# Parts of queries and keys placed by SBUF-to-SBUF DMAs from two queues, without DRAM, in a two-layer attention kernel

## The chip, the cores and the metric

One Trainium2 chip, all 8 cores. Every core computes the whole of layer 0; in layer 1 each core takes every eighth token (256 of 2048) as queries. The metric is the device time in microseconds of the slowest core.

## The reference

2048 tokens, width 128, 16 heads of 8 elements. What is computed, in order:

```python
# layer 0: softmax attention and a ternary network, both added to x
qkv = layernorm(x) @ Wqkv + bqkv ; q, k, v = split(qkv)
scores = einsum(q, k / sqrt(8)) + causal_mask
out0 = softmax(scores) @ v @ Wout + bout
h = bitlinear(x, w_fc) + gate * (x @ v.T @ fast_b.T @ u.T)
ffn0 = bitlinear(relu(h) ** 2, w_proj)
# layer 1: linear attention with rotated q, k, then softmax attention
# with rotated q, k (halves), causal, then 8 experts, top 2
q = q * cos + rotate_half(q) * sin ; k = k * cos + rotate_half(k) * sin
attn = softmax(where(causal, -inf, q @ k.T / sqrt(8))) @ v @ wo
out = moe(rmsnorm(...), w_router, wg, wu, wd)
```

## The kernel before

Scores need float32 accuracy and are computed in bf16: each query and key is split into three bf16 parts (high, middle, rest), and six products of parts are summed by one matmul that contracts over 48 rows. Row group r of a head's 48 rows (8 rows each, one per element) holds a query part out of (0, 0, 0, 1, 1, 2) and a key part out of (0, 1, 2, 0, 1, 0). Heads are taken in pairs: one head of a pair stands in partitions 0 to 47, the other in 64 to 111. The tiles `queries` (`qs`) and `ks` hold these rows, 2048 columns in chunks of 512.

**Front 0** (`layer0_front`). Tokens are normalised, turned and projected in units, `PROJECTED`: (query or key, chunk) in the order q3, k3, k0, k1, k2, and then, late, q2, q1, q0. For each unit PE projects 128x512 (L362), ACT writes the float32 result to `flat` and its bf16 high part to `parts` (both L195), DVE subtracts (L271), ACT casts the middle part (L200), DVE subtracts again (L275, semaphore `split`). In between ACT moves turned tokens to `cols` (`columns`, L204), which PE's next projections need. ACT's program is an order written by hand. For the three late units DVE does the cast too; their three steps are put between units 14, 28 and 42 of the attention (`between`). `parts` lies in the buffer `a0_probs`, in which the attention's exponentials are written later.

**Placement.** SP waits for `split` of a unit, writes its three parts to DRAM in six-fold order with three DMAs (`write_parts`, L94), and, one unit later for the early ones, reads them back into the 48 rows of each half with two DMAs (`stage_parts`, L102).

**Attention** (`attention`). Four blocks of 512 queries (3, 2, 1, 0) by four groups of four heads make 16 jobs. For each job PE first computes all scores for the row maxima (L863, masks L873), DVE reduces them (L1062); the maxima are turned and SP places them as two more rows of `queries` (L836); then come score products (L922), exponentials on ACT (L991) and products with the values (L944). A planner made the order of all events from assumed costs and arrival times; it is fixed for each layer. PE waits for `q_staged` and `k_staged` of a chunk when it first uses it. For block 3, the first 12 maximum units use keys 3, then come keys 0, 1, 2. ACT's first exponential waits for `probs_free`, that all parts have left the buffer. The network of layer 0 (L955, L961, L1001, L1006) is interleaved.

**Front 1** (`layer1_front`) is alike with five units in the order k3, k2, own queries (256 columns), k1, k0. DVE multiplies by cos and sin (L1504), POOL adds (L1492), ACT casts part 0 (L1417), DVE subtracts (L1514), ACT casts part 1 (L1417), DVE subtracts (L1519). `parts1` has three slots, so the cast of unit 3 waits until the parts of unit 0 have left theirs. Interleaved on ACT are moves of columns (L1410, L1427, L1452), values (L1421) and the linear attention's (L1431, L1435); PE's linear products are L1367. The attention of layer 1 begins when front 1 has ended on PE and DVE.

Of the kernel before, what the change touches and what calls it, by code (L numbers as in the profile page):

```python
# [13 lines left out]
P = 128  # L14
S = 2048
# [25 lines left out]
Q_RUNS = ((0, False, 3), (1, False, 2), (2, False, 1))  # L41
K_RUNS = ((0, True, 3), (0, True, 2), (0, True, 1))
PRODUCTS = sum(count for _, _, count in Q_RUNS)
SCORE_ROWS = PRODUCTS * D
SHIFT_ROWS = 2

STORED, STAGED = 16 * len(Q_RUNS), 16 * 2
# [7 lines left out]
AX = mybir.AxisListType  # L55

# [16 lines left out]
class Core:  # L73
# [11 lines left out]
    def dram(self, name, shape, dt):  # L85
        return self.nc.dram_tensor(name, shape, dt, kind="Internal").ap()
# [18 lines left out]
def layer0_front(core, ps, c, x_chunks, first_weights, others, weights, qs, ks, rows_of, ones, wqkv, bias, bias_v, bout, w_fc,  # L105
                 w_proj, fbT, v, x, xn, cols, tern, m1, values, parts, parts_dram, q_staged, k_staged):
# [28 lines left out]
    stored = [core.sem(f"p0_stored{u}") for u in range(U)]  # L135
# [14 lines left out]

    def sync(sp):
# [12 lines left out]
        def write(u):  # L164
            y, n = PROJECTED[u]
            sp.wait_ge(split, u + 1)
            write_parts(sp, parts_dram[y, :, :, columns_of(n)], parts[:, u], K_RUNS if y else Q_RUNS, stored[u])

        def stage(u):
            y, n = PROJECTED[u]  # L170
            sp.wait_ge(stored[u], STORED)
            stage_parts(sp, rows_of[y], parts_dram[y, :, :, columns_of(n)], n, (k_staged if y else q_staged)[n])

        for u in range(LATE):
            write(u)
            if u:
                stage(u - 1)
        stage(LATE - 1)
        for u in range(LATE, U):
            write(u)  # L180
            stage(u)
        sp.wait_ge(ones_placed, 32)

    def scalar(act):
# [3 lines left out]
        def parts_of(u):  # L188

            y = PROJECTED[u][0]  # L190
            act.wait_ge(mm, u + 1)
            if u >= FR:
                act.wait_ge(rested, u - FR + 1)
            for out, sem in ((flat[:, u % FR, :], moved), (parts[:, u, 0, :], high)):
                act.activation(out, ps[:, 4 + u % 2, :], ACT.Identity, bias=(biask[:] if y else bias[:, 0:1]),  # L195
                               scale=(SM_SCALE if y else 1.0)).then_inc(sem, 1)

        def middle_of(u):
            act.wait_ge(rested, u + 1)
            act.copy(parts[:, u, 1, :], rest[:, u % RR, :]).then_inc(middle, 1)  # L200

# [198 lines left out]
    return programs, tern_made, biased, late, [(sem, STORED) for sem in stored]  # L400
# [338 lines left out]
def attention(nc, core, ps, tag, plan, c, qs, ks, values, masks, wo, base, out, q_staged, k_staged, probs, probs_free=(),  # L739
# [81 lines left out]
    with nc.Block() as block:  # L821
# [20 lines left out]
        def _(pe):  # L842
# [4 lines left out]
            def unit(u):  # L847
# [4 lines left out]
                if kind == "max":  # L852
# [8 lines left out]
                    for m, pr in enumerate(prs):  # L861
                        for b, half in enumerate(halves):
                            ins = pe.matmul(ps[:, bank + b, m * w:(m + 1) * w],  # L863
                                            qs[rows(half, False), cq, 2 * j + pr, i * P:(i + 1) * P],
                                            ks[rows(half, False), 2 * j + pr, kc * CH:kc * CH + w],
# [45 lines left out]
            def scores(k, s):  # L911
# [9 lines left out]
                for m, pr in enumerate(prs):  # L921
                    ins = pe.matmul(bank[:, m, skip:W], ks[rows(half, True), 2 * j + pr, t * P:(t + 1) * P],  # L922
# [318 lines left out]
def layer1_front(core, ps, norms, first_in, sooner_in, sooner, later, qs, rows_of, wl, wf, tables, own_tables, cols, xcols, flat, turn, rest,  # L1241
                 by_token, pick, blocks, heads, ident, x, x_own, values, parts_dram, q_parts_dram, q_staged, k_staged):
# [25 lines left out]
    stored = [core.sem(f"f1_stored{y}") for y in range(2)]  # L1268
# [17 lines left out]

    def sync(sp):
# [4 lines left out]
        def stage(u):  # L1292
            n = UNITS[u]
            sp.wait_ge(stored[u % 2], STORED * (u // 2 + 1))
            if n is None:
                stage_parts(sp, rows_of[0], q_parts_dram, 0, q_staged[0])
            else:
                stage_parts(sp, rows_of[1], parts_dram[1, :, :, chunk(n)], ORDER[n], k_staged[ORDER[n]])

        waiting = []  # L1300
        for u, n in enumerate(UNITS):
            sp.wait_ge(split, u + 1)
            dram = q_parts_dram if n is None else parts_dram[1, :, :, chunk(n)]
            write_parts(sp, dram, parts[:, u % PARTS, :, 0:wide(u)], Q_RUNS if n is None else K_RUNS, stored[u % 2])

            waiting.append(u)
            while len(waiting) > (0 if u == U - 1 else 1):
                stage(waiting.pop(0))
# [98 lines left out]
    def scalar(act):  # L1407
# [366 lines left out]
def build(nc, a, out):  # L1774
    with ExitStack() as outer:
# [7 lines left out]
        ks = core.sb("ks", [P, H // 2, S], BF16)  # L1783
        parts_dram = core.dram("parts", (2, P, PRODUCTS, S), BF16)
        q_parts_dram = core.dram("q_parts", (P, PRODUCTS, OWN), BF16)
# [192 lines left out]
```

## Time and profile before

| | us |
|---|---|
| median of 3 runs | 672.41 (669.13 to 674.72) |
| the profiled execution | 666.58 |
| its slowest core's span (core 1) | 664.9 |
| its fastest core's span (core 4) | 653.2 |
| PE busy | 593.0 (89%) |
| DVE busy | 522.6 (79%) |
| ACT busy | 400.3 (60%) |
| SP's queue and ACT's queue, share of 16 DMA engines | 15.5% and 3.5% |

The profile shows one execution on the slowest core. PE is TensorE, DVE VectorE, ACT ScalarE, POOL GpSimd, SP SyncE; ACTq and SPq are the DMA issues of an engine's instruction stream. A wait is listed before the instruction that waited, with what ended it. The page's chain of work that ended last covers only the expert stage at the end, so timelines are used for the two fronts.

### The profile page before, as it was taken

The page shows a single profiled execution, that of the slowest core. Times are in us where ns is not written, and L with a number is a line of the kernel's source. Part 1 is how long each engine was busy: PE and PEld are TensorE (multiplying, and loading weights), DVE is VectorE, ACT ScalarE, POOL GpSimd, SP SyncE. Part 2 cuts the span into 40 slices and gives each one's busy share as a digit, 9 for nine tenths or more (in the row PEclk, how much of TensorE's full clock was granted, in tenths as well). Part 3 has the DMA queues.
Part 4 walks back from the last instruction along what each step waited for, and adds up shares of the span by engine and source line. Part 5 has one row for each costly group of instructions (what it writes and reads, how often), then busy time and mean ns, then how long its engine had stood idle before and what let it go on. Part 6 is the DMA issues. An engine that isn't in the chain of part 4 may idle for free. (4 is left out here: it accounts for less than half of the span.)

```text
span 664.9 us, 12962 instructions; the slowest of 8 cores (653.2 to 664.9 us)
## 1 busy us (share of the span) xinstructions
PE 593.0 (89%) x4978; PEld 275.0 (41%) x4978; DVE 522.6 (79%) x1068; ACT 400.3 (60%) x911; POOL 122.6 (18%) x167
## 2 busy tenths in 40 slices
PE   3689889999999999999999999988777588988598
PEld 1433343232433242333333344434555125565497
DVE  4868889999999899999999988885475788761444
ACT  2521128988786888798898868774134126646242
POOL 3683330120101010101101111243243100000000
PEclk9868888999999899999999999995688658896699
DMA  5896530000000000000002100000149702041000
GB/s 133 212 243 155 124 63 1 1 2 1 2 1 2 1 2 2 0 2 2 2 1 85 45 2 1 3 2 0 52 109 213 160 1 94 17 152 30 1 1 9
DMA packets 35542, 32.13 MB, mean 48 GB/s; under 512 B 7156, under 2 KB 33924, under 8 KB 35220
## 3 DMA queue, kind: packets, MB, share of 16 engines
q1 hardware_dynamic: 31288, 23.95, 15.5%
q10 hardware_dynamic: 4192, 7.34, 3.5%
q8 instruction: 40, 0.66, 0.4%
q14 instruction: 22, 0.18, 0.1%
HBM read 21.17 MB, written 9.96 MB: 47 GB/s over the span
## 5 line engine op out<-in xcount | busy, mean ns | idle before, releaser
L1062 DVE TENSOR_REDUCE a_part_max<-psum 128x1 f32<-128x512 f32 (+5 forms) x624 | 396.2, 698 | 36.7 <-PE psum L873 17.8
L991 ACT ACTIVATE a_probs<-psum 128x512 f32<-128x512 f32 (+8 forms) x768 | 332.6, 532 | 119.2 <-PE psum L922 66.3
L863 PE MATMUL psum<-ks,queries 48*128 48x512 bf16 (+3 forms) x736 | 195.3, 376 | 19.5 <-DVE a_part_max L1062 12.0
L922 PE MATMUL psum<-queries,ks 50*128 50x512 bf16 (+15 forms) x896 | 177.9, 327 | 6.2 <-DMA queries<-a_max_rows 3.8
L944 PE MATMUL psum<-a_probs,values 128*9 128x512 f32 (+15 forms) x1792 | 177.1, 484 | 4.6 <-POOL a_probs L1025 2.9
L863 PEld LDWEIGHTS psum<-ks,queries 48*128 48x128 bf16 x736 | 52.5, 94 | 168.3 <-DVE a_part_max L1062 142.7
L922 PEld LDWEIGHTS psum<-queries,ks 50*128 50x128 bf16 x896 | 56.5, 95 | 75.1 <-ACT a_probs L991 44.3
L1025 POOL TENSOR_SCALAR_AFFINE_SELECT a_probs<-a_probs 128x512 f32<-128x512 f32 x64 | 40.8, 638 | 216.7 <-ACT a_probs L991 216.5
L944 PEld LDWEIGHTS psum<-a_probs,values 128*9 128x9 f32 x1792 | 30.0, 90 | 48.7 <-issue 30.0
L873 PE MATMUL psum<-future,rows 64*128 64x128 bf16 (+2 forms) x384 | 45.3, 221 | 0.0
L873 PEld LDWEIGHTS psum<-future,rows 64*128 64x128 bf16 x384 | 31.7, 97 | 12.0 <-issue 1.9
L1001 ACT ACTIVATE hidden<-psum 128x512 f32<-128x512 f32 x16 | 9.8, 612 | 24.4 <-PE psum L955 24.4
L1044 POOL TENSOR_TENSOR x<-a_down_out,x 128x128 f32<-128x128 f32 x16 | 7.8, 490 | 89.4 <-ACT a_down_out L1006 89.4
L1038 POOL TENSOR_TENSOR hidden<-hidden 128x512 f32<-128x512 f32 x16 | 16.7, 1043 | 35.5 <-ACT hidden L1001 35.5
L884 PE MATMUL psum<-ident,a_ctx_rows 128*128 128x36 f32 x144 | 21.0, 294 | 1.8 <-ACT a_ctx_rows L1012 1.8
L884 PEld LDWEIGHTS psum<-ident,a_ctx_rows 128*128 128x128 f32 x144 | 19.7, 211 | 6.6 <-issue 4.4
L1698 ACT ACTIVATE moe_silu<-psum 128x256 f32<-128x256 f32 x24 | 9.0, 385 | 21.6 <-PE psum L1679 15.8
L961 PE MATMUL psum<-projT,hidden 128*128 128x128 f32 x128 | 22.0, 324 | 0.0
L955 PE MATMUL psum<-cols,fcT 128*128 128x512 f32 x32 | 20.9, 738 | 0.0
L961 PEld LDWEIGHTS psum<-projT,hidden 128*128 128x128 f32 x128 | 18.6, 224 | 4.5 <-issue 2.7
L1006 ACT COPY a_down_out<-psum 128x128 f32<-128x128 f32 x16 | 4.4, 275 | 26.1 <-PE psum L961 26.0
L1738 DVE TENSOR_TENSOR moe_hidden<-psum,moe_silu 128x256 f32<-128x256 f32 x24 | 10.0, 424 | 12.0 <-ACT moe_silu L1698 12.0
(201 smaller groups left out, 511.9 us busy)
## 6 DMA issues: line engine op xcount, KB each, us to landing
ks<-parts SPq DMA_DIRECT2D x16, 384.0 KB, 7.8
parts<-a_probs SPq DMA_DIRECT2D x8, 384.0 KB, 3.6
queries<-parts SPq DMA_DIRECT2D x8, 384.0 KB, 6.1
parts<-a_probs SPq DMA_DIRECT2D x8, 256.0 KB, 3.9
queries<-in_tables ACTq DMA_DIRECT2D x1, 2048.0 KB, 8.5
parts<-parts SPq DMA_DIRECT2D x4, 384.0 KB, 5.5
gates<-in_wg ACTq DMA_DIRECT2D x1, 1536.0 KB, 6.9
ups<-in_wu ACTq DMA_DIRECT2D x1, 1536.0 KB, 8.1
```

The source lines that it names most:

```text
L863: ins = pe.matmul(ps[:, bank + b, m * w:(m + 1) * w], qs[rows(half, False), cq, 2 * j + pr, i * P:(i + 1) * P], ks[rows(half, False), 2 * ...
L873: ins = pe.matmul(ps[:, bank + b, 0:len(prs) * w].rearrange("p (m w) -> p m w", w=w)[:, :, masked + after:], c["rows64"][these, part], hid ...
L884: ins = pe.matmul(ps[:, bank, i * HR:(i + 1) * HR], ctx_rows[:, n % 2, i * P:(i + 1) * P], heads_of_rows, start=True, stop=True)
L922: ins = pe.matmul(bank[:, m, skip:W], ks[rows(half, True), 2 * j + pr, t * P:(t + 1) * P], qs[rows(half, True), cq, 2 * j + pr, skip:W], s ...
L944: ins = pe.matmul(ps[32 * g:32 * g + D + 1, O0, skip:W], values[:, t, HQ * j + g, :], probs[:, k % RING, g % 2, g // 2, skip:W], start=(t ...
L955: ins = pe.matmul(ps[:, bank_of(b), :], fcT[:, what * P:(what + 1) * P], cols[:, n * CH:(n + 1) * CH], start=True, stop=True)
L961: ins = pe.matmul(ps[:, bank_of(b), 0:P], relu[:, g, what * P:(what + 1) * P], projT[:, g, :], start=(g == 0), stop=(g == G - 1))
L991: act.activation(probs[:, k % RING, half, prs[0]:prs[-1] + 1, skip:W], ps[:, bank_of(b), :].rearrange("p (h q) -> p h q", h=HB)[:, :, skip:W],
L1025: pool.affine_select(out=corner, in_=corner, compare_op=ALU.is_ge, fill=0.0, base=0, pattern=[[0, 2], [0, 2], [1, masked]], channel_multip ...
L1038: pool.tensor_tensor(relu[:, g, :], relu[:, g, :], relu[:, g, :], ALU.mult).then_inc(squared, 1)
L1062: dve.tensor_reduce(part_max[live, b, :, kc].rearrange("p (h m i) -> p h m i", h=2, m=2)[:, halves[0]:halves[-1] + 1, prs[0]:prs[-1] + 1, ...
L1738: dve.tensor_tensor(hidden[:, u % (2 * HC), :], ps[:, u % G, OWN:], silu[:, u % G, :], ALU.mult).then_inc(mixed, 1)
```

## The change

Parts go from their tile straight into the rows of `queries` and `ks`, with one DMA for each half and row group: source 64 partitions x 512 columns of one part (64 KB), destination 8 partitions x (8 head pairs x 512). For this the projection weights, biases and rotary tables are permuted on the host (`SPREAD`), so that the 64 projected rows of one half are ordered by element and then by head pair, and `ks` is laid out by chunk. A unit takes 12 DMAs, six for part 0, four for part 1, two for part 2, each as soon as its part is made. In the early units of front 0 and in all units of front 1, ACT issues those of part 0 and part 1 for half 1, after waiting for its own cast (5 DMAs a unit), and SP the rest (7); for the late units SP issues all 12. The tensors in DRAM, the `stored` semaphores and the read back are gone. The exponentials, and the slots of `parts1`, now wait for the placements themselves.

```diff
-def write_parts(sp, parts_dram, parts, runs, stored):
-    place = 0
-    for part, rising, count in runs:
-        src = parts[:, part:part + count] if rising else parts[:, part:part + 1].to_broadcast([P, count, parts.shape[2]])
-        sp.dma_start(parts_dram[:, place:place + count], src).then_inc(stored, 16)
-        place += count
-def stage_parts(sp, rows_of, parts_dram, chunk, staged):
-    by_half = parts_dram.rearrange("(a b d) r t -> b (d r) a t", b=2, d=D)
-    for half in range(2):
-        sp.dma_start(rows_of(half, slice(64 * half, 64 * half + SCORE_ROWS), chunk), by_half[half]).then_inc(staged, 16)
+PARTS_OF_ROWS = {"q": (0, 0, 0, 1, 1, 2), "k": (0, 1, 2, 0, 1, 0)}
+STAGED = 16 * 2 * len(PARTS_OF_ROWS["q"])
+SPREAD = np.arange(P).reshape(H // 2, 2, D).transpose(1, 2, 0).reshape(P)
+def place_part(queue, operand, rows_of, chunk, part, source, halves, staged):
+    for half in halves:
+        for r, this in enumerate(PARTS_OF_ROWS[operand]):
+            if this == part:
+                row = 64 * half + D * r
+                queue.dma_start(rows_of(slice(row, row + D), chunk).rearrange("d a t -> d (a t)"),
+                                source[64 * half:64 * half + 64]).then_inc(staged, 16)
+BY_SYNC = ((0,), (0,), (0, 1))
...
     def sync(sp):
-        for u in range(LATE):
-            write(u)
-            if u:
-                stage(u - 1)
-        stage(LATE - 1)
-        for u in range(LATE, U):
-            write(u)
-            stage(u)
+        for u in range(U):
+            for part, made in enumerate((high, middle, split)):
+                sp.wait_ge(made, u + 1)
+                send(sp, u, part, BY_SYNC[part] if u < LATE else (0, 1))
...
         def parts_of(u):
...
+            if u < LATE:
+                act.wait_ge(high, u + 1)
+                send(act, u, 0, (1,))
         def middle_of(u):
             act.wait_ge(rested, u + 1)
             act.copy(parts[:, u, 1, :], rest[:, u % RR, :]).then_inc(middle, 1)
+            act.wait_ge(middle, u + 1)
+            send(act, u, 1, (1,))
...
             if u >= PARTS and y == 0:
-                act.wait_ge(stored[(u - PARTS) % 2], STORED * ((u - PARTS) // 2 + 1))
+                act.wait_ge(staged(u - PARTS), STAGED)
             act.copy(parts[:, u % PARTS, y, 0:wide(u)], source[:, u % RING, 0:wide(u)]).then_inc(done, 1)
+            act.wait_ge(done, u + 1)
+            send(act, u, y, (1,))
...
-        ks = core.sb("ks", [P, H // 2, S], BF16)
+        ks = core.sb("ks", [P, NC, H // 2, CH], BF16)
```

## Rows read from the trace of the kernel before

**Rows 1.** The cores' spans and mean granted TensorE clock.

```profile
core 1: 664.9 us, clock 0.894
...
core 4: 653.2 us, clock 0.914
```

**Rows 2.** Stretches: length, each engine's busy us, PEclk, DMA share, GB/s.

```profile
16.00:38.70 22.70, 15.61 (x55) 8.39 (x55) 14.69 (x30) 12.92 (x22) 16.03 (x17) 0.85 0.88 217
...
38.70:75.00 36.30, 32.55 (x129) 13.22 (x129) 31.32 (x52) 5.85 (x12) 19.34 (x17) 0.76 0.73 170
...
100.00:440.00 340.00, 336.41 (x2899) 121.09 (x2898) 316.65 (x596) 283.79 (x626) 41.82 (x66) 0.98 0.02 8
```

**Rows 3.** Timeline of ACT, front 0: start, us, engine, line, what.

```profile
14.65 0.69 ACT L195 ACTIVATE p_flat<-psum,bias 128x512 f32<-128x512 f32 x1 [2.19 <-PE psum L362]
...
15.24 0.68 ACT L195 ACTIVATE a_probs<-psum,bias 128x512 bf16<-128x512 f32 x1
...
23.59 0.62 ACT L200 CAST a_probs<-p_rest 128x512 bf16<-128x512 f32 x1 [1.95 <-DVE p_rest L271]
...
25.27 0.58 ACT L204 COPY cols<-psum 128x512 f32<-128x512 f32 x1
...
37.92 0.70 ACT L195 ACTIVATE a_probs<-psum,bias 128x512 bf16<-128x512 f32 x1
```

**Rows 4.** Timeline of PE, front 0.

```profile
25.91 2.08 PE L362 MATMUL psum<-cols,wqkv 128*128 128x512 f32 x2 [2.20 <-ACT cols L204]
...
32.58 4.48 PE L362 MATMUL psum<-cols,wqkv 128*128 128x512 f32 x6
...
38.72 0.30 PE L863 MATMUL psum<-ks,queries 48*128 48x128 bf16 x4 [1.66 <-ACT a_probs L195]
```

**Rows 5.** Timeline of SP's queue, the late key issues.

```profile
41.21 6.36 SPq L102 DMA_DIRECT2D ks<-parts  x4
```

**Rows 6.** Timelines of PE and DVE, end of front 1.

```profile
506.93 5.41 PE L1367 MATMUL psum<-wl,ups 128*128 128x256 f32 x16 [3.16 <-ACT ups L1427]
...
507.92 0.69 DVE L1519 TENSOR_TENSOR parts<-queries,parts 128x512 bf16<-128x512 f32 x1 [0.80 <-ACT parts L1417]
```

**Rows 7.** Timelines of PE and DVE, first maxima of layer 1.

```profile
525.75 1.04 PE L863 MATMUL psum<-ks,queries 48*128 48x512 bf16 x4 [2.59 <-DMA ks<-parts]
...
526.40 9.51 DVE L1062 TENSOR_REDUCE a_part_max<-psum 128x2 f32<-128x1024 f32 x8 [1.94 <-PE psum L863]
```

**Rows 8.** Timeline of SP's queue, single issues.

```profile
8.44 0.42 SPq L157 DMA_DIRECT2D uT<-in_uT  x1
...
8.90 0.42 SPq L157 DMA_DIRECT2D gate<-in_gate  x1
...
478.16 5.83 SPq L1290 DMA_DIRECT2D blocks<-in_blocks  x1
```

**Rows 9.** Timeline of ACT and its queue, the tables' load.

```profile
359.62 0.59 ACT L1012 COPY a_ctx_rows<-psum 128x512 f32<-128x512 f32 x1
...
359.62 0.37 ACTq L1842 DMA_DIRECT2D queries<-in_tables  x1
...
360.10 4.09 ACT L991 ACTIVATE a_probs<-psum 128x512 f32<-128x512 f32 x8
```

**Rows 10.** Max-row DMAs, durations in ns (min/median/max).

```profile
L836 SPq DMA_DIRECT2D queries<-a_max_rows x40: 610/610/774, 95.7 to 593.5; - x40
```

**Rows 11.** Timelines of DVE, SP's queue and ACT before the first exponential.

```profile
74.99 0.69 DVE L275 TENSOR_TENSOR a_probs<-p_rest,a_probs 128x512 bf16<-128x512 f32 x1
...
95.67 1.44 SPq L836 DMA_DIRECT2D queries<-a_max_rows  x2
...
98.82 1.58 ACT L991 ACTIVATE a_probs<-psum 128x512 f32<-128x512 f32 x3 [1.29 <-PE psum L922]
```

**Rows 12.** Two stretches of 2 us, DMA share and GB/s last.

```profile
30.00:32.00 2.00, 0.74 (x5) 0.53 (x6) 1.91 (x3) 0.62 (x1) 1.84 (x3) 1.00 1.09 343
...
524.00:526.00 2.00, 0.25 (x2) 0.16 (x4) 0.46 (x1) 0.00 (x0) 0.00 (x0) 0.50 1.12 172
```

More of the change, by code:

```diff
@@ L38 @@
 PICK0 = P - OK
[L41 to L44, printed above, removed]
+PARTS_OF_ROWS = {"q": (0, 0, 0, 1, 1, 2), "k": (0, 1, 2, 0, 1, 0)}
+SCORE_ROWS = len(PARTS_OF_ROWS["q"]) * D
 SHIFT_ROWS = 2
-STORED, STAGED = 16 * len(Q_RUNS), 16 * 2
+STAGED = 16 * 2 * len(PARTS_OF_ROWS["q"])
 SM_SCALE = float(1.0 / np.sqrt(D))
@@ L149, in x_load, with send @@
         queue.dma_start(*x_chunks[TOKENS[place]]).then_inc(x_landed[TOKENS[place]], 16)
+    def send(queue, u, part, halves):
+        y, n = PROJECTED[u]
+        place_part(queue, "qk"[y], rows_of[y], n, part, parts[:, u, part, :], halves, (k_staged if y else q_staged)[n])
     def sync(sp):
@@ L399, in layer0_front @@
     late = [split_late(u) for u in range(LATE, U)]
-    return programs, tern_made, biased, late, [(sem, STORED) for sem in stored]
+    return programs, tern_made, biased, late
 BANKS, RING = 7, 4
@@ L1285, in rotations, with staged, send @@
         return 2 * (m + 1) if m <= U else 2 * (U + 1) + 3 * (m - U)
+    def staged(u):
+        return q_staged[0] if UNITS[u] is None else k_staged[ORDER[UNITS[u]]]
+    def send(queue, u, part, halves):
+        y, n = (0, 0) if UNITS[u] is None else (1, ORDER[UNITS[u]])
+        place_part(queue, "qk"[y], rows_of[y], n, part, parts[:, u % PARTS, part, 0:wide(u)], halves, staged(u))
     def sync(sp):
@@ L1290, in sync @@
                 sp.dma_start(dst, src).then_inc(there, 16)
[L1292 to L1308, printed above, removed]
+        for u in range(U):
+            for part, made in enumerate((part0, part1, split)):
+                sp.wait_ge(made, u + 1)
+                send(sp, u, part, BY_SYNC[part])
         sp.wait_ge(later_in, LATER)
@@ L1789, in rows_in @@
         def rows_in(q):
-            return [lambda half, rows, n: q[rows, n], lambda half, rows, n: ks[rows, :, n * CH:(n + 1) * CH]]
+            return [lambda rows, n: q[rows, n], lambda rows, n: ks[rows, n]]
         def full(sems):
@@ L1845, in build @@
                       (lambda these, part, i, kc, w: c["future"][these, part], None),
-                      wo, x, x, full(q_staged[0]), full(k_staged[0]), probs, parts_stored, next_layer_loads, before=front, base_ready=(biased, 1),
+                      wo, x, x, full(q_staged[0]), full(k_staged[0]), probs, full(q_staged[0]) + full(k_staged[0]), next_layer_loads, before=front, base_ready=(biased, 1),
                       loads_after={2 * NQ - 1: load_tables},
@@ L1923, in shape_tables @@
     halves = (cos[head % (D // 2)], sin[head % (D // 2)] * sign_halves)
-    every = {"tables": np.stack(halves),
+    every = {"tables": np.stack(halves)[:, SPREAD],
              "token_tables": np.stack([cos.T[:, np.arange(D) // 2],
@@ L1939, in shape_tables @@
         late_rows = by_halves(np.tile(np.where(np.arange(P)[:, None] > mine[None, :OK], MASKED, 0.0), (1, 2))).astype(BF16_NP)
-        own.append({"pick": pick, "own_tables": np.stack([m[:, mine] for m in (*pairs, *halves)]),
+        own.append({"pick": pick, "own_tables": np.stack([m[:, mine] for m in (*pairs, *(m[SPREAD] for m in halves))]),
                     "late_columns": late_columns, "late_rows": late_rows})
```

37 lines of the change are left out of this document (12 added, 25 removed).

## Prediction

> **What bounds the kernel now.** I read the spans first. All eight cores run nearly the same program, and they end between 653.2 and 664.9 us, the longer ones at the lower granted clock [rows 1]. The profiled execution took 666.58 us, 1.7 us beyond its slowest span and 0.9% under the median of 672.41 us; I sum against it and carry the shift over to the median.
>
> The stage table is next [rows 2]. From 100 to 440 us PE and DVE are busy nearly all the time (336.4 and 316.7 of 340 us) and the DMA engines 2% of it. Nothing of the change lies there except that the keys are read at another address, with the same 48-row operands. What can move are the two fronts in which queries and keys are projected, split into three bf16 parts and placed, about 16 to 39 us and 476 to 520 us, and the waits of the attention that follows each.
>
> Then the end of front 0. The first maximum product starts on PE at 38.72 us, and what it waited for is ACT's last L195, part 0 of unit 7, not a DMA [rows 3, 4]. ACT's order leads there: column moves, part 0 and part 1 of units 0 to 4 in turn, each waiting for the engine before, and PE's last projection waits for a column move (25.27 us, then PE at 25.91). The DMA engines are very busy here (share 0.88), yet nobody waits: the last keys of the early units are issued from 41.21 us on [rows 5], while chunk 0, the next to be used, is only reached after 12 maximum units.
>
> Front 1 is alike: POOL's sum, ACT's cast, DVE's remainder, ACT's second cast, until ACT's column move (506.30) releases PE's linear products (506.93), and everything to the first maximum follows from them [rows 6]. Here one DMA is late: PE sits 2.59 us until keys are placed at 525.75 us, and DVE 1.94 us [rows 7].
>
> **The change part by part.**
> *Removed.* The write to DRAM, the wait for it and the read back: 5 DMAs on SP for each of 13 units (8 in layer 0, 5 in layer 1). In layer 0 no engine waited for them, so they are worth nothing there. In layer 1, keys no longer wait for the whole unit, nor travel twice: the last unit's third part is made by 508.6 us [rows 6], the placement of keys 1 ended about 525.7. Without DVE's idle time of 1.94 us its next reduction starts at 524.5 instead of 526.40: a gain of at most 1.9 us [rows 7].
>
> *Added on ACT.* In each of 10 early units ACT waits for its own part 0, issues 3 DMAs, waits for part 1, issues 2: 50 issues in all, 25 in each front. Queued behind them on ACT are the column moves and the next unit's part 0; PE waits for those, DVE for PE. Price of an issue: alone at the start of SP 0.42 us at a pitch of 0.47 us [rows 8], ACT's own 0.37 us [rows 9]; the only rows that already fold many SBUF partitions into few, `queries<-a_max_rows`, take 0.61 us, 0.63 with a gap [rows 10]. These are the bounds, 0.42 and 0.63 us a piece with the gap. I take 0.55, nearer to the folding row, since this too is SBUF to SBUF from 64 rows into 8. Each of the two waits breaks the overlap of consecutive activations, 0.15 us as an estimate from starts of 14.65 and 15.24 for instructions of 0.69 us [rows 3]. So a unit costs ACT 5 x 0.55 + 0.3 = 3.05 us, a front 15 us.
>
> ACT is idle much of this time, so not all of it counts. I replay front 0 in ACT's order with the durations of [rows 3]. Unit 0's high part ends at 15.9. Three issues move the column move by 1.8, unit 1's part 0 by 2.7 (two more issues); the idle time before the casts (1.95 us before unit 2's) absorbs part of the rest. Unit 2's high part is 4.9 later, unit 3's 6, the last column move 7.7 (33.7 instead of 26.0), and PE's projection of unit 4, which needs it, 7.8. From there no slack is left: unit 4's remainder on DVE, the value product, PE's late projections (4.48 us for six [rows 4]), ACT's last parts. First maximum at 46.5 instead of 38.7: **+7.8 us** (5.4 at 0.42, 9.2 at 0.63). DVE is busy from there on (31.3 of 36.3 us to 75 us, then full), so the shift stays. The same replay of front 1: own columns +3.1, part 0 of unit 3 +3.6, the column move before the linear products +5.8 (3.8 to 7.3). Late there is only ACT: **+5.8 us**.
>
> *Added on SP.* 7 issues in each early unit and 12 in each of the 3 late ones, at 0.55 about 4 and 6.6 us a unit, while units come every 5 us or more. SP serves nothing else then, save the next layer's loads and the first max-row DMAs. Those are issued at 95.67 us [rows 11]; unit 7's last part is made at 75.7 [rows 11] + 7.8 = 83.5, then two issues. Hidden.
>
> *The transfers themselves.* A unit is 0.79 MB in 12 pieces of 64 KB, each into 8 partitions; the kernel before writes from 128 partitions and places 48. Rows for those: 343 GB/s for mostly writes from 128 partitions, 172 GB/s when keys alone go into 48 rows, with the engines' share as high [rows 12]. So few partitions slow a transfer. Bounds for one stream into 8 partitions: 29 GB/s (8/48 of 172) and 171 GB/s (eight of sixteen engines at 343/16). I take the geometric middle, 70. SP's stream (0.46 MB a unit) and ACT's (0.33 MB) go to different halves and I let them run side by side: 6.6 us a unit. Keys 3 are there at about 16 + 13 + 2 = 31 us (needed 46.5), the five early units by 51, the late ones, which go in one stream at 11 us each, before 95; ACT's first exponential, which now waits for all placements because the parts lie in its buffer, comes at 98.82 + 7.8 [rows 11]. In layer 1 the last keys end near 520 us, needed at 535. Cover enough, at no cost; if it is gone, rival B. Part 0 of units 3 and 4 in front 1 must wait until units 0 and 1 are placed (three slots): about even for unit 4, 0.5 us.
>
> The Trainium skill, SBUF - State Buffer, section on the DMA port swizzle, says 4 neighbouring partitions share one port of about 27 GB/s, so that 8 partitions would reach two. By that a stream has 54 GB/s, an early unit takes 8.5 us, and the sum would be the same; the 172 GB/s into 48 rows agrees with it, no run here shows 8 rows.
>
> Sum: 7.8 + 5.8 + 0.5 - 1.9 = **+12.2 us**, 678.8 against 666.6, or 684 us beside the median. With both ends of the issue price: +7.8 to +15.1.
>
> **The rivals.**
> *B: the two streams share what one gets.* Then a unit of 0.79 MB at about 57 GB/s, twice the lower bound, takes 13.8 us. Eight units from 16 us end at 126; the first exponential comes at 128 instead of 107: +21. In layer 1, 4.5 units from 488.4 end at 550, and keys 0 arrive at 552, where before they were used at 531.2: +21 in place of +4.4. Sum 7.8 + 21 + 21 = +50 us, 722 us. It decides as soon as both streams together get under about 75 GB/s. For it: a full queue is seen to block an issuer (5.83 us for one small DMA [rows 8]), and on ACT that would stop compute too; SP's four key DMAs took 6.36 us to issue [rows 5]. Against it: the destinations of the two halves are far apart.
> The same page of the Trainium skill, in "Can I just issue two DMAs to hit both halves?", says that two at once measured only 6% over one. That is this rival as a rule, and would give the time of B; no run here shows two queues at once on two halves.
>
> *C: not slower, the issues cost ACT little.* At 359.62 us ACT's queue issued a DMA while its copy ran, and the next activation began at the usual pitch, 0.48 us later [rows 9]. If a row of issues mostly lay beside compute, at 0.1 us a piece, the fronts would grow by 1.5 and 1 us, and 1.9 come back: +0.6, 673 us, a little faster if the gaps take it all. Against it: here ACT waits for its own result first, so there is nothing left for the issue to lie beside. It decides if an issue costs less than about 0.15 us.
>
> **How the numbers follow.** Under about 1% this kernel's measurement can't tell a change from none. Forecast 55%, B 20%, C 25%. Of C a quarter, 6%, is faster by over 1% (it needs more than the 1.9 us stall, from the clock: cores at 0.894 and 0.914 lie 11.7 us apart [rows 1]); the rest of C and 7% of the forecast's low end are within 1%: 26%. Slower 68%. Range: down to 671 for C, up to 708 for the price's upper end, clock and a partial B; B in full stays outside.
>
> **What the profile after would show.** ACTq rows of 64 KB, 50 of them, 0.4 to 0.6 us each, with column moves behind them: the one of unit 4 at about 33 us. First maximum near 46 us, still released by ACT; in layer 1 the front some 6 us longer and no wait for keys in front of the reductions. DMA share at most a half of before with far fewer GB/s, and no parts in DRAM. Wrong would be: PE or ACT waiting for DMA into ks or queries (B), or ACTq issues without idle time of ACT around them (C).

## The result, and the profile after

The changed kernel takes 691.44 us (median of 6 runs, 688.50 to 693.28) against 672.49 us (669.13 to 674.72): a ratio of 1.028, 95% interval 1.024 to 1.032, or +19 us. Timed again beside the last experiments it gave 1.0279 [1.0252, 1.0306]. Every ratio below is against the kernel before timed beside that run, where its median was 666.35 to 666.79 us and not 672.49. Some executions of each kernel, several per cent longer and with a lower granted clock on one die, are left out of the ratios. The sign and the range of the prediction hold (684, 671 to 708); the forecast of +12.2 us took in two thirds of the loss.

First the spans; these rows answer to [rows 1].

```profile
core 0: 688.8 us, clock 0.855
...
core 4: 676.6 us, clock 0.886
```

To see where the time went I cut each core's trace in the same five places: from the arrival of x (4.2 to 8.0 us after the start, different on each core) to the first maximum product (front 0), on to the first transpose of layer 1 (attention 0), on to the first mask product of layer 1's maxima (front 1), on to where DVE first combines those maxima (first maxima), and the rest. Medians over the eight cores of one profiled execution each, in us; "again" is the changed kernel's second profile, the others are explained below.

| kernel | front 0 | attention 0 | front 1 | first maxima | rest | end | ratio, 95% interval |
|---|---|---|---|---|---|---|---|
| before | 30.5 | 438.0 | 40.9 | 17.2 | 124.4 | 657.1 | 1 |
| changed | 42.6 | 438.8 | 51.9 | 16.5 | 131.6 | 685.6 | 1.028 [1.024, 1.032] |
| changed, again | 42.6 | 439.3 | 50.9 | 16.1 | 123.8 | 678.0 | 1.028 [1.025, 1.031] |
| SP issues all | 30.7 | 438.4 | 47.2 | 16.5 | 125.7 | 664.4 | 1.009 [1.005, 1.013] |
| same, ACT keeps its waits | 29.8 | 439.9 | 47.7 | 16.1 | 124.6 | 665.2 | 1.009 [1.006, 1.013] |
| ACT's issues in front 0 only | 42.7 | 438.0 | 50.6 | 21.2 | 127.0 | 684.3 | 1.037 [1.029, 1.045] |
| ACT's issues in front 1 only | 30.3 | 439.6 | 51.7 | 16.1 | 122.5 | 666.2 | 1.012 [1.005, 1.018] |
| front 0: ACT's issues later | 38.9 | 438.0 | 51.1 | 16.1 | 123.6 | 674.1 | 1.022 [1.019, 1.025] |
| ACT issues part 0 only | 38.9 | 437.9 | 50.9 | 16.1 | 124.3 | 673.2 | (no interval) |
| ACT's issues of front 0 cut in two | 59.9 | 438.9 | 50.8 | 16.1 | 125.0 | 697.1 | 1.056 [1.054, 1.058] |
| SP issues all, five slots | 30.2 | 439.6 | 40.8 | 24.3 | 127.4 | 668.1 | 1.011 [1.007, 1.014] |
| changed, five slots | 42.8 | 438.2 | 50.1 | 16.1 | 122.6 | 675.3 | 1.023 [1.019, 1.028] |
| that, last unit half on ACT | 30.3 | 439.3 | 42.8 | 21.9 | 126.1 | 667.1 | 1.012 [1.007, 1.017] |
| front 1 through DRAM again | 30.3 | 440.8 | 41.7 | 16.6 | 126.1 | 661.2 | 1.002 [0.999, 1.005] |

The loss is in the two fronts, +12.1 and +10 to +11 us; attention 0 and the first maxima move by 1 us or so. The rest, 7 us longer in the first profile, is not the change's: there the granted clock of core 0 was 0.81 from 579 to 619 us, in the second profile 0.97, and the rest came back to 123.8 us. So the second profile, 678.0 - 657.1 = +21 us, is the one that agrees with the timed +19. The timed ratio is the same in both batches, as both kernels were 5 to 6 us slower in the first (672.49 and 691.44 us, against 666.36 and 685.95).

Now the views, core 0 of the changed kernel. The rows of before are of core 1, where x arrives 2.8 us later (7.25 against 4.45 us), so times from the start of the two can't be compared as they stand. Stretches, answering to [rows 2, 12] (length, busy us of PE, PEld, DVE, ACT and POOL, PEclk, DMA share, GB/s; the last is the rest):

```profile
16.00:38.70 22.70, 11.77 (x34) 7.51 (x34) 9.89 (x21) 8.72 (x15) 12.89 (x14) 0.62 0.54 128
38.70:75.00 36.30, 30.90 (x128) 13.61 (x128) 26.92 (x46) 7.49 (x14) 16.98 (x13) 0.76 0.41 65
25.00:30.00 5.00, 1.93 (x3) 0.90 (x4) 2.09 (x4) 1.29 (x3) 4.70 (x8) 0.72 0.55 152
100.00:440.00 340.00, 334.76 (x2850) 121.11 (x2854) 315.65 (x593) 277.81 (x611) 40.70 (x63) 0.97 0.02 8
...
524.00:526.00 2.00, 0.00 (x0) 0.00 (x0) 0.51 (x1) 0.00 (x0) 0.00 (x0) 0.50 0.60 90
...
579.00:619.00 40.00, 37.17 (x627) 24.70 (x626) 28.68 (x39) 22.15 (x68) 0.00 (x0) 0.81 0.36 103
```

Every engine did less in the first stretch: DVE 9.89 in place of 14.69 us, and ACT, which set the pace, 8.72 in place of 12.92. An engine that waits for its own queue is not counted as busy, so the bottleneck looks idle. The DMA share is lower too, 0.54 in place of 0.88. The granted clock is lower as well, 0.62 against 0.85, but the chain below shows that this costs little. What fills the time is only in the timeline of ACT and its queue, front 0, answering to [rows 3]:

```profile
27.43 0.58 ACT L192 COPY cols<-psum 128x512 f32<-128x512 f32 x1 [2.24 <-issue]
27.91 0.62 ACT L186 CAST a_probs<-p_rest 128x512 bf16<-128x512 f32 x1
28.56 1.40 ACTq L92 DMA_DIRECT2D ks<-a_probs  x2
30.18 0.69 ACT L178 ACTIVATE p_flat<-psum,p_biask 128x512 f32<-128x512 f32 x1 [1.65 <-PE psum L350]
30.76 0.68 ACT L178 ACTIVATE a_probs<-psum,p_biask 128x512 bf16<-128x512 f32 x1
31.47 2.15 ACTq L92 DMA_DIRECT2D ks<-a_probs  x3
33.67 0.58 ACT L192 COPY cols<-psum 128x512 f32<-128x512 f32 x1 [2.23 <-issue]
```

A unit is a closed chain: cast, 1.40 us of issues, two activations, 2.15 us of issues, column move. The gap put down to PE before 30.18 is 1.65 us, of which 1.40 were two issues; PE, at the lower clock, keeps ACT only 0.2 us beyond them. PE's side of it, and the first maximum, answering to [rows 4]:

```profile
34.31 2.07 PE L350 MATMUL psum<-cols,wqkv 128*128 128x512 f32 x2 [2.46 <-ACT cols L192]
...
45.97 0.30 PE L851 MATMUL psum<-ks,queries 48*128 48x128 bf16 x4 [1.40 <-issue]
```

The column move of 33.67 us is the one forecast "at about 33", and the first maximum at 45.97 was forecast "near 46". Both agree by luck: x came 2.8 us earlier on this core. Counted from the arrival of x, the column move is 11.2 us later than before (29.2 against 18.0), not 7.7, PE's projection behind it as well (29.9 against 18.7), and the first maximum 10.0 us (41.5 against 31.5), not 7.8.

The price of an issue, all placements of the kernel by queue (ns, min/median/max), which answers to [rows 8 to 10] for SP and ACT:

```profile
L92 SPq DMA_DIRECT2D queries<-a_probs x43: 613/613/829, 13.1 to 85.9; - x43
...
L92 ACTq DMA_DIRECT2D ks<-a_probs x20: 624/732/749, 19.6 to 41.2; - x20
L92 ACTq DMA_DIRECT2D ks<-parts x20: 623/625/771, 498.1 to 528.3; - x20
```

Front 1, timelines of ACT and PE, answering to [rows 6, 7]:

```profile
518.48 0.58 ACT L1404 COPY values<-psum 128x512 f32<-128x512 f32 x1 [2.00 <-issue]
518.96 0.62 ACT L1398 CAST parts<-queries 128x512 bf16<-128x512 f32 x1
519.62 1.42 ACTq L92 DMA_DIRECT2D ks<-parts  x2
523.17 0.62 ACT L1398 CAST parts<-queries 128x512 bf16<-128x512 f32 x1 [3.58 <-DMA ks<-parts]
523.82 2.16 ACTq L92 DMA_DIRECT2D ks<-parts  x3
526.02 1.07 ACT L1410 COPY ups<-psum 128x512 f32<-128x512 f32 x2 [2.23 <-issue]
```

```profile
526.65 6.69 PE L1348 MATMUL psum<-wl,ups 128*128 128x256 f32 x16 [5.46 <-ACT ups L1410]
```

Issues before nearly every operation of ACT, and one real wait for a DMA: the cast of unit 4 finds its slot, that of unit 1, free only at 523.1 us (a wait of 2.35 to 3.58 us on seven of the eight cores). PE's linear products wait 5.46 us in place of 3.16. The stall before the first maxima is gone on core 1 and four others: DVE reduces without a break on all cores, as it did on cores 0, 4 and 6 before.

```profile
541.51 14.17 DVE L1050 TENSOR_REDUCE a_part_max<-psum 64x2 f32<-64x1024 f32 x12
```

The late placements are covered, as forecast: the last is issued at 85.9 us, and ACT's first exponential, answering to [rows 11], waits for PE:

```profile
105.80 2.56 ACT L979 ACTIVATE a_probs<-psum 128x512 f32<-128x512 f32 x5 [0.92 <-PE psum L910]
```

The issue beside running compute, [rows 9], looks as before: one DMA of 0.37 us on ACT's queue beside a copy, and the next activation 0.47 us after the copy began.

```profile
368.15 0.58 ACT L1000 COPY a_ctx_rows<-psum 128x512 f32<-128x512 f32 x1
368.16 0.37 ACTq L1823 DMA_DIRECT2D queries<-in_tables  x1
368.63 3.60 ACT L979 ACTIVATE a_probs<-psum 128x512 f32<-128x512 f32 x7
```

### The profile page after: what moved, and what is told of

It is laid out like the page before. It is cut to its first block and busy times, and to the rows that moved or that the text cites. A ratio compares the mean times of both kernels' runs of the same rounds, so it can differ in the third digit from the quotient of the medians.

```text
span 688.8 us, 13053 instructions; the slowest of 8 cores (676.6 to 688.8 us)
## 1 busy us (share of the span) xinstructions
PE 608.4 (88%) x4978; PEld 286.3 (42%) x4978; DVE 523.2 (76%) x1068; ACT 399.7 (58%) x911; POOL 122.2 (18%) x167
## 5 line engine op out<-in xcount | busy, mean ns | idle before, releaser
L1013 POOL TENSOR_SCALAR_AFFINE_SELECT a_probs<-a_probs 128x512 f32<-128x512 f32 x64 | 40.8, 639 | 219.9 <-ACT a_probs L979 219.8
L861 PEld LDWEIGHTS psum<-future,rows 64*128 64x128 bf16 x384 | 32.0, 98 | 12.1 <-issue 3.0
L949 PE MATMUL psum<-projT,hidden 128*128 128x128 f32 x128 | 21.9, 323 | 0.0
L943 PE MATMUL psum<-cols,fcT 128*128 128x512 f32 x32 | 21.2, 750 | 0.0
L350 PE MATMUL psum<-cols,wqkv 128*128 128x512 f32 x16 | 12.3, 870 | 9.9 <-ACT cols L192 8.7
```

Source lines behind the costliest of these rows:

```text
L861: ins = pe.matmul(ps[:, bank + b, 0:len(prs) * w].rearrange("p (m w) -> p m w", w=w)[:, :, masked + after:], c["rows64"][these, part], hid ...
L943: ins = pe.matmul(ps[:, bank_of(b), :], fcT[:, what * P:(what + 1) * P], cols[:, n * CH:(n + 1) * CH], start=True, stop=True)
L949: ins = pe.matmul(ps[:, bank_of(b), 0:P], relu[:, g, what * P:(what + 1) * P], projT[:, g, :], start=(g == 0), stop=(g == G - 1))
L1013: pool.affine_select(out=corner, in_=corner, compare_op=ALU.is_ge, fill=0.0, base=0, pattern=[[0, 2], [0, 2], [1, masked]], channel_multip ...
```

## The experiments

All are edits of the changed kernel unless said. "SP", "ACT" are the issuing queues.

### Is it ACT's issues? SP issues all

```diff
-BY_SYNC = ((0,), (0,), (0, 1))
+BY_SYNC = ((0, 1), (0, 1), (0, 1))
-            if u < LATE:
-                act.wait_ge(high, u + 1)
-                send(act, u, 0, (1,))
...
-            act.wait_ge(middle, u + 1)
-            send(act, u, 1, (1,))
...
-            act.wait_ge(done, u + 1)
-            send(act, u, y, (1,))
```

> SP issues all 12 placements of every unit, ACT issues none and has no wait of its own. Theory A (ACT's time for waiting and issuing, 25 issues of 0.62 to 0.73 us in each front, is the whole loss): the stretch from the landing of x to the first maximum product falls from 42.6 back to 30 to 32 us, front 1 from 51.9 to about 41; SP needs 60 x 0.66 = 40 us in front 1, so keys 0 come up to 3 us late there. Time 670 to 677. Rival B (transfers into 8 partitions on 8 engines are the limit): with one stream instead of two the keys come later still, PE waits for DMA before the first maxima, time 690 or more.

Measured 1.009 [1.005, 1.013], 671.72 us. Front 0 is back at 30.7 us: all of its +12 was ACT's. Front 1 gives back only 4 to 5 of its 10 to 11 us, and ACT (core 3) shows what stands there instead, for the casts of units 3 and 4:

```profile
501.77 0.62 ACT L1393 CAST parts<-queries 128x512 bf16<-128x512 f32 x1 [2.59 <-DMA ks<-parts]
...
511.14 0.62 ACT L1393 CAST parts<-queries 128x512 bf16<-128x512 f32 x1 [7.38 <-DMA ks<-parts]
```

### The wait or the issue? ACT keeps its waits, SP issues

```diff
-BY_SYNC = ((0,), (0,), (0, 1))
+BY_SYNC = ((0, 1), (0, 1), (0, 1))
...
             if u < LATE:
                 act.wait_ge(high, u + 1)
-                send(act, u, 0, (1,))
...
             act.wait_ge(middle, u + 1)
-            send(act, u, 1, (1,))
...
             act.wait_ge(done, u + 1)
-            send(act, u, y, (1,))
```

> As the kernel with all issues on SP, but ACT keeps its wait for its own part (10 waits in each front). Theory A with the split that the prediction used (0.15 us a wait): each front 1 to 2 us longer than with SP alone, 673 to 680. If the waits, not the issues, carry the loss: near 690.

Measured 1.009 [1.006, 1.013], front 0 29.8 us. A wait of ACT for its own result costs nothing that can be measured; the forecast had 0.15 us for each of 20.

### One front at a time

ACT's issues stay in front 0 and go out of front 1:

```diff
-                send(sp, u, part, BY_SYNC[part])
+                send(sp, u, part, (0, 1))
...
-            act.wait_ge(done, u + 1)
-            send(act, u, y, (1,))
```

> Front 0 as changed (25 issues on ACT), front 1 with all placements on SP. Theory A: front 0 stays at 42 to 43 us, front 1 returns to about 41 us, so 682 to 686, halfway between. Rival B: front 1 stays at 50 or more.

The complement takes the issues out of front 0:

```diff
-                send(sp, u, part, BY_SYNC[part] if u < LATE else (0, 1))
+                send(sp, u, part, (0, 1))
...
-                send(act, u, 0, (1,))
...
-            send(act, u, 1, (1,))
```

> The complement of the run with ScalarE's issues in front 0 alone: front 0 all by SyncE, front 1 as in the changed kernel. If the fronts' costs add, front 0 is 30 to 31 us, front 1 50 to 52 us (ScalarE's issues there), and the time 1.015 to 1.020 of the kernel before. If the cost in front 1 came from the streams of front 0 or from a clock lowered by it, front 1 falls to 47 and the time to 1.009.

Front 0 goes its own way in each, 42.7 and 30.3 us, and ACT's issues make front 1 51.7 us without front 0's: the fronts' costs are separate. The second run's 1.012 and the +12 us of front 0 (1.8%) add up to 1.030, near the 1.028 of both. The first run, 1.037 and 689.56 us where 682 to 686 were expected, does not fit the sum: with SP alone front 1 and its maxima took 50.6 + 21.2 us, in the run with SP alone everywhere 47.2 + 16.5, for the same instructions. The transfers were slower there: from 8 to 20 us after SP's first key issue of layer 1 they moved 67 to 71 GB/s on every core, against 79 to 100 on seven cores of the run with SP alone everywhere. Why stays open.

### ACT's issues moved to later places in its order

In front 0 each unit's five issues go behind the next unit's casts and column move:

```diff
+        def sends(u):
+            for part, made in enumerate((high, middle)):
+                act.wait_ge(made, u + 1)
+                send(act, u, part, (1,))
...
             middle_of(place)
+            sends(place - 1)
```

> In front 0 ACT's 25 issues stay on ACT, but those of unit u stand behind the casts and column move of unit u+1 (the last two units' behind the late units), so that fewer instructions of the front are queued behind them. Front 1 unchanged. Theory A (it is what is queued behind that costs): front 0 falls from 42.6 to 34 to 39 us, time 683 to 688. If the time goes with the number of issues wherever they stand: no change, 691.

Measured 1.022 [1.019, 1.025], front 0 38.9 us: a third of the +12 is saved by the order alone. ACT (core 3) shows that an issue can begin beside a running cast, but that five do not fit beside it:

```profile
25.73 0.62 ACT L183 CAST a_probs<-p_rest 128x512 bf16<-128x512 f32 x1 [0.64 <-DVE p_rest L263]
25.74 3.33 ACTq L92 DMA_DIRECT2D ks<-a_probs  x5
29.11 0.69 ACT L178 ACTIVATE p_flat<-psum,p_biask 128x512 f32<-128x512 f32 x1 [2.77 <-issue]
```

### The dose: fewer issues, and twice as many

Fewer: ACT issues part 0 only, three a unit.

```diff
-BY_SYNC = ((0,), (0,), (0, 1))
+BY_SYNC = ((0,), (0, 1), (0, 1))
-            act.wait_ge(middle, u + 1)
-            send(act, u, 1, (1,))
...
-            act.wait_ge(done, u + 1)
-            send(act, u, y, (1,))
+            if y == 0:
+                act.wait_ge(done, u + 1)
+                send(act, u, y, (1,))
```

> ScalarE issues only part 0 of half 1: three issues a unit in place of five, in both fronts; SyncE takes the other two. If ScalarE's time is so many issues by 0.6 to 0.7 us and nothing else, front 0 loses 3/5 of the +12 us: 30.5 + 7.3 = 37.8 us, and front 1, where the fewer issues also leave more of the stream to SyncE, 49 to 51 us; time 1.016 to 1.022 of the kernel before. If the price is the wait and the break in ScalarE's work at each unit and not the number of issues, front 0 stays at 41 to 43 us and the time near the changed kernel's.

Front 0 38.9 us (37.8 expected). Front 1 did not move, 50.9: what ACT saved in issues it lost at the slot, where it waited 1.5 us in the changed kernel's second profile (core 3) and here

```profile
519.91 0.62 ACT L1396 CAST parts<-queries 128x512 bf16<-128x512 f32 x1 [4.42 <-DMA ks<-parts]
```

Its two comparable times (679.47 and 681.75 us) are too few for an interval.

More: each of ACT's issues in front 0 is two, of 256 columns each.

```diff
+def place_pieces(queue, operand, rows_of, chunk, part, source, half, staged, pieces):
...
+            for i in range(pieces):
+                these = slice(i * wide, (i + 1) * wide)
+                queue.dma_start(rows_of(slice(row, row + D), chunk)[:, :, these],
+                                source[64 * half:64 * half + 64, these]).then_inc(staged, 16)
...
-                send(act, u, 0, (1,))
+                send_pieces(act, u, 0)
...
-            send(act, u, 1, (1,))
+            send_pieces(act, u, 1)
```

> In front 0 each of ScalarE's issues is cut into two of half the columns: twice the issues, the same bytes, twice the pieces of half the size; SyncE's are not cut, front 1 is as changed. If an issue costs ScalarE a fixed 0.6 to 0.7 us whatever it carries, 25 issues more add 25 x 0.62 = 15 us and front 0 is 55 to 60 us, the time 1.045 to 1.055. If the price goes by the bytes (the issue waits for room in the queue as the stream drains), front 0 stays at 42 to 45 us and the time near the changed kernel's.

1.056 [1.054, 1.058], front 0 59.9 us. A piece of half the bytes costs the issuer as much as a whole one (0.72 us, the median over 40, core 2):

```profile
L94 ACTq DMA_DIRECT2D ks<-a_probs x40: 623/717/1493, 25.2 to 61.7; - x40
```

So with 0, 15, 25 and 50 issues front 0 takes 30.7, 38.9, 42.6 and 59.9 us. The last 25 add 17.3 us, 0.69 each: each counts with its full length. The first 25 add 0.48 each; the rest is put down to ACT's idle time, which the first ones can still use up.

### Is it the slot? A part buffer for each unit of layer 1

The five parts lie in the probabilities' buffer, as in layer 0, and the first exponential waits for the placements.

```diff
-    PARTS = 3
-    parts = core.sb("parts1", [P, PARTS, 3, CH], BF16)
+    PARTS = 5
...
+                parts1 = probs1[:].rearrange("p k h m q -> p (k h m q)").bitcast(BF16)[:, 0:5 * 3 * CH].rearrange(
+                    "p (u r q) -> p u r q", u=5, r=3)
```

With SP issuing all:

> SyncE issues every placement, ScalarE none, and layer 1 has a parts slot for each of its five units, so no cast can wait for a placement. My theory now (what is left of front 1's +6 us with SyncE alone is ScalarE's wait for a slot, because one stream into 8 partitions drains slowly): the wait of 7 to 9 us ahead of the fourth unit's first cast is gone, front 1 falls from 47 us to 41 to 44, and of the gain up to 4 us comes back as PE or VectorE waiting for the last keys in the first maxima, which grow from 16.5 to 17 to 21 us. Time 0.997 to 1.006 of the kernel before. Rival (the slot only stands for a late stream: the same lateness shows up behind it): front 1 falls, the first maxima grow by as much, and the time stays at 1.009. Rival two (slot not the cause, front 1 is long for another reason such as the layout of the keys): front 1 stays at 47.

The wait is gone and front 1 is 40.8 us, as in the kernel before. But the first maxima grow from 16.5 to 24.3 us and the ratio is 1.011 [1.007, 1.014]: the rival is right, the slot only stood for a late stream. SP's 60 issues alone take 41.3 us there (core 0), and the last wait for keys ended 45.3 to 48.8 us after the first of them: most of the lateness is already in the issuing. PE now waits where it first needs keys (core 0):

```profile
520.49 1.03 PE L846 MATMUL psum<-ks,queries 48*128 48x512 bf16 x4 [2.40 <-DMA ks<-a_probs]
...
528.56 1.04 PE L846 MATMUL psum<-ks,queries 48*128 48x512 bf16 x4 [3.98 <-DMA ks<-a_probs]
```

The changed kernel with the same five slots:

> The changed kernel with a parts slot for each of layer 1's five units. Front 0 is untouched and stays at 42.6 us. In front 1 the measured slot wait was 3.6 us on core 0; without it front 1 falls from 51.9 to 48 to 50 us if the slot's wait was on the path, the rest of its +11 being ScalarE's issues (20 of 0.65 to 0.73 us, about 14 us, of which some ran in idle time). If ScalarE's issues alone set the front, the wait goes into the next issue and front 1 stays at 51 to 52. Time 1.020 to 1.030 of the kernel before.

1.023 [1.019, 1.028], front 1 50.1 us, against 50.9 in the second profile of the changed kernel. So the slot was worth about 1 us there (the timed ratios differ by 0.5%, with intervals that overlap); ACT's 25 issues make 50.1 - 40.8 = 9.3 us of front 1.

### Layer 0 direct, layer 1 through DRAM

The kernel before, with layer 0's placements direct and by SP alone:

```diff
+        for u in range(U):
             y, n = PROJECTED[u]
+            for part, made in enumerate((high, middle, split)):
+                sp.wait_ge(made, u + 1)
+                place_part(sp, "qk"[y], rows_of[y], n, part, parts[:, u, part, :], (0, 1), (k_staged if y else q_staged)[n])
```

> Direct placement in layer 0 only, by SyncE alone; layer 1's parts go through DRAM as before, with its waits, and nothing is issued on ScalarE. If front 0 costs nothing with SyncE's issues and all of the remaining 0.9 per cent is front 1's, the time is 0.995 to 1.003 of the kernel before, front 0 30 to 31 us, front 1 41 us. If the layout of the keys or the smaller traffic costs or gives something in layer 0's attention it shows as a time off 1 by over 0.5 per cent with att0 changed by as much.

1.002 [0.999, 1.005]: front 0 30.3, front 1 41.7. The direct path itself costs nothing in layer 0, nor does it give anything that can be measured, though it takes layer 0's parts out of DRAM. A little had been there to gain: in the kernel before the first maximum product waited for keys on four of the eight cores, though not on the core of [rows 4], and started 0.9 to 1.5 us later than ACT's last part allowed. The first of them, core 0, where ACT's last part ended at 33.18 us:

```profile
34.40 0.30 PE L863 MATMUL psum<-ks,queries 48*128 48x128 bf16 x4 [2.52 <-DMA ks<-parts]
```

### A second queue where ACT is idle

As SP alone with five slots, but the last unit's half 1 is issued by ACT after its last operation of the front:

```diff
+                send(sp, u, part, (0,) if u == U - 1 else (0, 1))
...
+        for part_, made in enumerate((part0, part1, split)):
+            act.wait_ge(made, U)
+            send(act, U - 1, part_, (1,))
```

> SyncE issues all but six placements, with a parts slot for each unit of layer 1; ScalarE issues the six of the last unit's half 1, after its last operation of front 1, where it stood idle for 26 us. With SyncE alone the last key issue ended at 533.2 us, 16.0 us after the 24 last ones began, at 0.67 us each; with 18 in place of 24 it ends 4.0 us sooner, and ScalarE's six run beside them from 523.5 to 527.5 us. So the first maxima fall from 24.3 to 20 to 21.5 us, front 0 (30.2) and front 1 (40.8) stay, and the time is 1.003 to 1.007 of the kernel before against 1.011 with SyncE alone. Rival (the drain and not the issues bounds the last keys, and a second stream shares what one gets): the first maxima stay at 24 us and the time at 1.011.

My expectation missed: 1.012 [1.007, 1.017], and front 1 with its maxima 64.6 us against 65.1. SP finished its issues sooner, the keys came hardly sooner. From SP's first key issue to the end of the last wait for keys (core 0) it is 534.5 - 487.1 = 47.4 us with two queues, and 528.6 - 483.3 = 45.3 us with one. Core 0 is the extreme: the medians over the cores are 47.1 and 48.0 us. Stretches of core 0; the first is that of one queue, five slots, from the last 24 key issues on:

```profile
508.30:513.00 4.70, 4.23 (x22) 3.23 (x24) 2.52 (x7) 2.90 (x6) 2.35 (x3) 1.00 0.40 82
513.00:518.00 5.00, 2.51 (x14) 0.30 (x10) 4.88 (x8) 1.26 (x2) 2.04 (x2) 0.76 0.57 83
518.00:523.00 5.00, 1.71 (x10) 0.29 (x8) 3.26 (x4) 0.00 (x0) 0.00 (x0) 0.50 0.57 98
```

and that with ACT's queue as the second, from about where it joins (its six issues begin at 518.12 us):

```profile
517.00:522.00 5.00, 3.50 (x16) 0.76 (x16) 3.14 (x5) 0.65 (x2) 1.08 (x1) 0.58 0.57 81
522.00:527.00 5.00, 0.46 (x4) 0.00 (x0) 1.76 (x2) 0.00 (x0) 0.00 (x0) 0.50 0.61 89
527.00:531.00 4.00, 1.44 (x6) 0.29 (x8) 1.68 (x2) 0.00 (x0) 0.00 (x0) 0.50 0.57 111
```

From 513 us on the share is 0.57 to 0.61 in both and the rate 81 to 111 against 83 to 98 GB/s. The keys needed first came later (PE waited 6.21 us for them), and not only because the last unit's pieces went beside them: from 8 to 20 us after the first key issue, long before ACT's queue joined, SP alone moved 67 to 71 GB/s on every core here, and 79 to 98 in the run with one queue, with the same instructions. That difference stays open, and it hides what the second queue is worth. The Trainium skill, SBUF — State Buffer, section "Can I just issue two DMAs to hit both halves?", has two at once at 6% over one. These runs neither show it nor refute it: on core 0 the two kernels move about as much, but from 32 to 44 us after the first key issue the medians over the cores are 96 GB/s with the second queue and 82 without. Nor does front 0 tell, where two queues moved 152 GB/s at 25 to 30 us and SP alone about 100, as SP's issues set that pace (core 0, SP issues all):

```profile
23.85 31.87 SPq L92 DMA_DIRECT2D ks<-a_probs  x48
```

That is 0.66 us for each 64 KB, 99 GB/s. Where SP's issues had piled up (ACT keeps its waits, core 2, 70 to 75 us), SP's queue alone moved 143 GB/s.

### The changed kernel again

> The changed kernel once more, beside the others of this batch. Front 0 42.6 us, front 1 51.9, first maxima 16.5 as before. Two readings of the rest of the kernel (the time from layer 1's first maxima to the end), which was 7 us longer in the first profile: if the lower granted clock there belonged to that execution and not to the change, the rest is 122 to 126 us here, as in five of the variants, and the ratio comes down to 1.022 to 1.027; if the change causes it, the rest is again 130 to 132 us and the ratio 1.028 to 1.032.

Ratio 1.0279 [1.0252, 1.0306], rest 123.8 us. The profile's rest came down as the first reading said, the timed ratio did not: my first reading wrongly let it follow one profiled execution, and the lower clock of that one says nothing of the timed runs. The ratio had nothing to come down from, as the kernel before had been slower in that batch too.

## Why the prediction was right, and where its sizes were off

*What bounds, and the mechanism.* Right for the loss. ACT's order set both fronts, the issues queued behind its casts pushed column moves and PE's projections, and there was no cover: taking ACT's issues out restored front 0 to 30.7 us with everything else of the change in place. "In layer 0 no engine waited" for the round trip held on the core of the rows, not on four others, where PE waited up to 1.5 us for keys.

*The price of an issue.* This term was mis-sized: 0.55 us taken, 0.62 to 0.73 measured on ACT, pitch 0.65 to 0.72. The lower bound came from DMAs of another kind; the folding row of [rows 10], 0.61 and 0.63 with its gap, was this very kind, and even that upper bound was passed on ACT. A unit cost ACT 2.17 + 1.40 us and small gaps, about 3.6, in place of 2.75 for the issues.

*The waits.* 0.3 us a unit, in truth nothing measurable (1.009 with them and without).

*How much lay beside idle time.* The replay let 7.8 of 15 us through in front 0; 12.1 of about 18 came. The replay gave 5.4 at 0.42 and 9.2 at 0.63, 18 us per us of price; at 0.70 that is 10.5. So the price explains 2.7 of the missing 4.3 us. The other 1.6 are the replay's; I take it that it kept too much of ACT's idle time as slack, though the engines that ACT waits for had been pushed too, and no run tests that. In front 1 the replay had +5.8 and the issues measure 9.3 (five slots); its own bounds, 3.8 and 7.3, give 8.5 at 0.70, so there the price explains most of the miss.

*The slot.* 0.5 us forecast; unit 4 waited 3.58 us in the first profile and 2.28 in the second (core 0; 2.35 and 1.55 on core 3), and about 1 us was gained by taking it out. With SP alone it was 5.1 to 8.6 us for one cast. The wait is where the stream's rate first shows.

*The stall given back.* 1.9 us forecast; the first maxima went from 17.2 to 16.1 us in the median over cores, 1.1. The row stood for core 1; cores 0, 4 and 6 did not have it.

*The transfers.* This term was mis-sized too: 70 GB/s for each of two streams side by side, 140 together. In front 0 both together moved 80 to 159 GB/s (stretches of 5 us), SP alone about 100, which is the pace of its issues; in front 1 both together moved 65 to 103 GB/s from 500 to 540 us (core 0) and SP alone 52 to 100. So the engines were still busy with layer 1's placements and the load behind them until about 544 us, where the forecast had the last keys near 520. That the transfers are hidden held, but partly since ACT's own delay gives them time: with ACT free, front 1's stream is 8 us late. The prediction cited the Trainium skill, SBUF — State Buffer, section on the DMA port swizzle, and took 54 GB/s into 8 partitions as the rate of a stream; front 0's streams go above it. That does not test the section, as successive DMAs of a stream go to different groups of 8 partitions and no run times one alone.

*Rival B* did not come as time, but a part of its mechanism did. PE waited for no key in either front of the changed kernel. Yet in front 1 both streams together fell under the 75 GB/s at which the prediction let B decide (65 to 73 GB/s from 505 to 520 us), no more than SP alone gets there, and ACT's wait for a DMA into `ks` is one of the signs that it named for B. What was wrong is B's size: 57 GB/s and +21 us in each front, where front 0 moved 80 to 159 GB/s and front 1 lost about 1 us by it.

*Rival C* fell: issues lay beside compute only for the length of the one instruction that was running (368.16 us, and 25.74 us of the run with later issues); in a row they blocked ACT for the rest of their length.

*The sum* with measured sizes (second profile): 12.1 + 10.0 - 1.1 = +21.0 us, close to the +20.9 of the ends; the timing has +19. The forecast of +12.2 fell short by the price of an issue above all, and by the slack that the replay kept.

Where the expected gain of the change went: taking DRAM and its round trip out of front 0 is worth nothing that can be measured (direct placement there is 1.002), and in front 1 the saving is spent on issuing twelve DMAs a unit from either queue. If ACT issues, ACT is late; if SP does, the keys are. No version beat the kernel before; the best was the one that keeps DRAM for layer 1.

## What to carry to other kernels

Count the issues before the bytes: a DMA that folds rows into few partitions cost its issuer 0.6 to 0.7 us here, for 32 KB as for 64 KB, and a compute engine that issues several in a row stands still meanwhile without being counted as busy. Put them on a queue with nothing behind it, or behind the operations that others wait for (the order alone saved 4 of 12 us). Merging them was not tried. And when a wait for a buffer goes away by adding buffers, look at the next consumer: here the 6 us saved came back as 8 us of waiting for the same transfers.

## What the runs showed of the hardware

- The price of an issue on ACT didn't depend on its size: 0.62 to 0.73 us for 64 KB, 0.72 for 32 KB.
- Placements into 8 partitions never went beyond a DMA share of about 0.6 while they alone were running, with one queue or two, where the kernel before reached 1.09 and 1.12 [rows 12]. At shares of 0.5 to 0.6 the rates ranged from 65 to 159 GB/s; what sets them stays open. With SP alone the same instructions of front 1 moved 67 to 71 GB/s in two kernels (8 to 20 us after its first key issue), mostly 79 to 100 in two and 66 to 83 in a fifth.
- Over the same 40 us (579 to 619) the mean granted clock of core 0 was 0.81 in one execution of the changed kernel and 0.97 in another, PE busy 37.17 and 34.57 us for as many products; the rest was 7 us longer in the first. The row of the second profile:

```profile
579.00:619.00 40.00, 34.57 (x630) 23.73 (x631) 27.08 (x38) 22.28 (x69) 0.00 (x0) 0.97 0.44 121
```
